# A graph network's message pass: three of four chunks multiplied on ScalarE and one on VectorE, instead of two and two

**Trace summary.** How to read it: one execution, slowest core, us unless ns; L and a number is a source line. 1 busy time by engine, 2 the same in 40 slices (tenths; PEclk the granted TensorE clock), 3 DMA queues, 4 the chain that set the end, 5 groups by cost and what they waited for, 6 DMA issues and landing times. The chain is left out here.

```text
span 9165.9 us, 178640 instructions
## 1 busy us (share of the span) xinstructions
PE 7585.8 (83%) x42663; PEld 3591.6 (39%) x42663; DVE 5705.2 (62%) x15055; ACT 3291.9 (36%) x7108; POOL 5517.7 (60%) x5563
## 2 busy tenths in 40 slices
PE   4788888888888888888888659999998399999981
PEld 3333333333333333333333534444444244444441
DVE  5899999999999999999999661111111311111114
ACT  2566666666666666666666340000000200000002
POOL 0666666666666666666666127666665176666650
PEclk9788888888888888888888879999999699999995
DMA  5666666666666666666666548777778387777782
GB/s 199 184 208 201 205 208 206 201 202 208 205 196 208 207 206 200 206 208 205 198 207 210 188 154 256 250 243 242 251 241 209 117 265 249 249 255 253 248 215 96
DMA packets 1012555, 1938.65 MB, mean 212 GB/s; under 512 B 243126, under 2 KB 845487, under 8 KB 998320
## 3 DMA queue, kind: packets, MB, share of 16 engines
q1 hardware_dynamic: 687702, 1145.09, 36.9%
q0 software_dynamic: 266496, 757.95, 29.7%
q10 hardware_dynamic: 57920, 30.22, 1.1%
HBM read 1536.63 MB, written 396.02 MB: 211 GB/s over the span
## 5 line engine op out<-in xcount | busy, mean ns | idle before, releaser
L564 POOL DMA_INDIRECT msg_rows<-table,msg_idx x3232 | 3301.3, 1021 | 1557.2 <-issue 896.1
L1076 PE MATMUL conv_ps_dense<-conv_adj,split 128*128 128x484 bf16 x14112 | 3028.8, 373 | 169.7 <-DMA conv_adj<-counts 76.3
L1041 POOL DMA_INDIRECT conv_rows<-conv_table,conv_idx x2304 | 2197.9, 954 | 1570.5 <-issue 742.3
L609 PE MATMUL msg_ps_count<-msg_code_marks,msg_row_marks 128*128 128x363 bf16 x6666 | 1599.7, 363 | 761.0 <-DVE msg_code_marks L751 566.5
L869 ACT ACTIVATE msg_counts<-msg_ps_count 128x363 bf16<-128x363 f32 x3333 | 1541.7, 503 | 1683.7 <-PE msg_ps_count L609 1349.9
L1076 PEld LDWEIGHTS conv_ps_dense<-conv_adj,split 128*128 128x128 bf16 x14112 | 1351.3, 97 | 1720.5 <-issue 179.0
L593 PE MATMUL msg_ps_sum<-msg_hid,msg_onehot 128*64 128x257 f32 x6464 | 1803.4, 415 | 12.0 <-ACT msg_hid L858 12.0
L1099 DVE TENSOR_TENSOR cols<-cols,conv_ps_dense 128x11 f32 x2112 | 352.5, 167 | 1942.5 <-DVE cols L1099 1290.3
L653 DVE TENSOR_TENSOR msg_rows<-msg_rows,msg_ps_e 128x576 f32<-128x576 f32 x1616 | 1205.8, 746 | 187.3 <-PE msg_ps_e L581 168.2
L1675 ACT ACTIVATE cols<-cols,colc 128x896 f32<-128x896 f32 x28 | 29.1, 1041 | 3546.8 <-DVE cols L1682 3546.8
L609 PEld LDWEIGHTS msg_ps_count<-msg_code_marks,msg_row_marks 128*128 128x128 bf16 x6666 | 530.5, 103 | 1866.3 <-issue 1020.6
(11 more groups left out here) (211 smaller groups left out, 3279.9 us busy)
## 6 DMA issues: line engine op xcount, KB each, us to landing
conv_adj<-counts SPq DMA_DIRECT2D x1344, 423.5 KB
counts<-msg_counts SPq DMA_DIRECT2D x101, 2964.5 KB, 11.6
msg_ea_t<-in_ea_t SPq DMA_DIRECT2D x408, 128.0 KB
msg_ea_n<-in_ea_n SPq DMA_DIRECT2D x408, 128.0 KB
msg_rows<-table,msg_idx POOLq DMA_INDIRECT x3232, 3.0
conv_rows<-conv_table,conv_idx POOLq DMA_INDIRECT x2304
msg_window<-acc SPq DMA_DIRECT2D x404, 64.2 KB
acc<-msg_window SPq DMA_DIRECT2D x404, 64.2 KB
```

What stands on the lines that cost most here:

```text
L564: nc.gpsimd.indirect_dma_start(rows[:, k, t, :], None, m["table"], bass.IndirectOffsetOnAxis(idx[:, k * TG + t:k * TG + t + 1], axis=0)).t ...
L609: ins = nc.tensor.matmul(ps_count[:, n % 2, 0:MW], row_marks[:, 2 * p + j, :], code_marks[:, p - PAIRS_OF[k][0], j, c * MW:(c + 1) * MW], ...
L1041: nc.gpsimd.indirect_dma_start(rows[:, r, t, :], None, m["conv_table"][layer], bass.IndirectOffsetOnAxis(idx[:, r * TG + t:r * TG + t + 1] ...
L1076: last = nc.tensor.matmul(ps_dense[k][:, 0:dense], m["split"][:, c * CH_B + b, q * D:(q + 1) * D], adj[:, n % A_RING, :, :, b * SW:(b + 1) ...
```

**Old kernel.**

- time, median of 3: 9133.37 us (9126.61 to 9138.29)
- profiled execution, its own time: 9167.65 us
- its span in the profile: 9165.9 us
- busy in the span: TensorE, VectorE, ScalarE, GpSimd: 7585.8, 5705.2, 3291.9, 5517.7 us
- busy from 3000 to 4500 us (in the message pass): the same four: 1252.98, 1416.18, 923.90, 1018.95 us
- granted TensorE clock from 3000 to 4500 us: 0.85

**Reference program.**

```python
row, col = (edge_index[0], edge_index[1])
msg_in = jnp.concatenate([x[row], edge_attr], axis=-1)
h = msg_in @ W1 + b1
h = jax.nn.gelu(_layernorm(h, g1, be1), approximate=False)   # (h - mu) * rsqrt(var + EPS) * gamma + beta
msg = h @ W2 + b2
agg = jax.ops.segment_sum(msg, col, num_segments=x.shape[0])
u = jnp.concatenate([x, agg], axis=-1) @ Wu + bu
u = jax.nn.gelu(_layernorm(u, gu, beu), approximate=False)
return u + x
```

**Modification.** One of the four chunks of each group is multiplied by `scale` on VectorE, and three by ScalarE, each with a `shift` on VectorE behind it. In the odd step the `shift` of chunk 1 stands behind the join of chunk 2, and the two `scale` of chunk 1 are gone. The loops over `range(DVE_CH * CHUNK)`, `range(DVE_CH, NC_CH)` and `range(DVE_CH * CHUNK, TG)` follow the constant.

```diff
@@ -37,7 +37,7 @@
 RING = 4
 CHUNK = 2
 NC_CH = TG // CHUNK
-DVE_CH = NC_CH // 2
+DVE_CH = 1
 D = 128
 ED = 32
 H = 256
@@ -791,9 +791,8 @@
                 join(s, i, k, 1)
                 scale(s - 2, kl, pair, 1)
                 place(s - 2, (k - 2) % RING)
-                scale(s - 2, kl, pair, 2)
                 join(s, i, k, 2)
-                scale(s - 2, kl, pair, 3)
+                shift(s - 2, kl, 1)
                 join(s, i, k, 3)
                 var_products(s, i, k)
                 if not isinstance(s, int):
```

**Forecast.** VectorE was taken to set the pace, 1416 of 1500 us busy. The tail's +0.56 us less 0 to 0.19 gave +0.37 to +0.56 a pair, times 202 +75 to +113, taken as +100: 9233 us, 8 in 10 between 9190 and 9268.

**After the run.** Change in run time: +1.6%.

The changed kernel takes 9280.6 us (median of 3 runs, 9277.11 to 9283.14) against 9133.37: ratio 1.0162, 95% interval 1.0138 to 1.0185. It is slower by 147 us, more than the 100 us forecast and above the range's 9268. The profiled execution before is one of 9167.65 us; the profiled one after took 9277.11.

A forecast was written before the change was run, and what follows sets the result against it.

The forecast's parts named there:

- 0.56 us more in the even step's tail: Even step: six ScalarE products end at 3021.36, so VectorE's row marks come at 3022.06 instead of 3021.50, 0.56 us later.
- pair of 24.4 us: Message pass: an even and an odd step together take 24.4 us, read between joins at 3000.95 and 3025.39, 202 times.
- nothing absorbs it, and it costs just itself: Later row marks also delay TensorE's counts, which already wait for them, so the 0.56 us counts in full, 202 times.
- the odd step saves 0 to 0.19 us: Odd step: two multiplies less and one shift more save VectorE 0.19 us, mostly lost waiting for TensorE in the even step.
- The even step's lighter work, another 0.19 us: Even step: VectorE's lighter work saves 0.19 us, counted in full only if the wait for ScalarE is absorbed.
- The other side that was named: TensorE, not VectorE's tail, closes the loop; the ScalarE wait is absorbed, 77 us go, 9057 us; chance of faster 0.07.

**Why the direction was right and the size too small.**

**The main cause.** The kernel got slower (9133.37 to 9280.6 us) because VectorE now waits for ScalarE at the one place of the loop where it has nothing else to do, and because that delay makes TensorE work longer at its lower clock. In the even step VectorE and ScalarE start together when the reciprocal root is done, and VectorE has nothing to do between its multiplies and its shifts. With three of four chunks on ScalarE the last shift waits for six ScalarE products. The stretch from VectorE's first multiply to the row marks behind the shifts grew from 2.77 to 3.21 us on average: 0.44 us for each pair of an odd and an even step (202 pairs), though VectorE has less to do. The code marks come as much later, and TensorE waits for them (566.5 us in total before, 654.6 after). With the split changed in the even step alone the kernel took 1.0149 of the time before (interval 1.0132 to 1.0166), nearly all of the whole change's 1.0162; with the row marks moved ahead of the shifts, so that the products are ready when the shifts come, 0.998 (0.9971 to 0.999), with ScalarE's load unchanged.

**Forecast: 0.56 us more in the even step's tail**, the stretch from the first multiply to the row marks. Right in mechanism, somewhat too large. Six products took 2.50 us and not 2.55, and the step from ScalarE's end to the shift took about 0.04 us and not 0.1: 0.44 on average. The forecast's pair of 24.4 us was one pair; 168 of them average 24.12, which its sum does not use.

**Forecast: nothing absorbs it, and it costs just itself (202 times its length).** This is the step that failed: the sum has no term for what the delay does to TensorE's matmuls behind it. A delay here costs more than itself. The kernel before with one spare VectorE instruction ahead of the tail, a pure delay of 0.40 us a pair or 81 us, took 1.015 of the time before (1.0133 to 1.0167), 137 us. The changed kernel's 0.44 x 202 = 89 us of tail became 132 us in the profiled pass and 147 in the median. What was added lies in a run of matmuls behind TensorE's idle gap, from the odd step's second batch of edge products to the even step's third join. There TensorE works almost without a pause (0.3 us idle in every one of these kernels), and the run took 12.51 us before, 13.01 after, 12.98 with the spare instruction. TensorE stood at 1.2 GHz for 4.98, 5.86 and 5.87 us of it. Pair by pair within one kernel the run's length follows the time at 1.2 GHz with a slope of 0.60 (before, correlation 0.97), 0.49 (after) and 0.53 (with the spare instruction, 0.99 in both): about 10 us of work at 2.4 GHz plus half of the time at 1.2. Length less half of the time at 1.2 GHz is 10.01, 10.08 and 10.05 us. So 0.88 us more at the lower level gives 0.44 of the 0.50 us.

The Trainium skill, "TensorE: Matmul & The Clock Gate", has this under "Part 1: The HAM clock gate": "the default state is throttled, and activity releases the throttle". The trace agrees as far as it goes: TensorE was mostly idle (0 of 2.66 us busy in one pair of the changed kernel) ahead of the fall to 0.50. The same page of the Trainium skill, under "Terms", prices time at half rate at time x (1 - K/N), half of it here; by that rule, as an estimate, 0.88 us costs 0.44. The measured slopes of 0.49 and 0.53 agree; the 0.60 of the kernel before is somewhat above it.

Against the 0.50 us stand 0.32 us by which the run starts sooner behind the row marks (5.19 to 4.87). ScalarE's evictions waited 306.7 us in total for the store of the counts before and 73.9 after; the store takes about the same time (11.6 and 11.0 us from issue to landing), and the longer loop hides it. The pairs bear this out: in every second one, where the first eviction behind a store falls, the run started 5.71 us behind the row marks before and 5.06 after, in the others 4.68 in both. So: 0.44 + 0.50 - 0.32 = 0.62 us a pair, and the pair did grow from 24.12 to 24.74 us.

The two misses of size went against each other: with the tail as it was, 0.44 us, and nothing else changed, the forecast's own sum would have been +51 to +89 us, still further from 147. That +100 came as near as it did is partly luck.

**Forecast: the odd step saves 0 to 0.19 us.** The saving is there and brings nothing. With the split changed in the odd step alone the ratio was 0.9997 (0.9987 to 1.0006). The even step's third join waits for TensorE's product, and what VectorE saves ahead of it turns into that wait: VectorE's waits for these products went from 168.2 to 200.9 us in total. The forecast's +100 allowed for some of it; the end of the term that counts nothing was the right one. The even step's lighter work, another 0.19 us, shows only where VectorE does not wait: with the row marks moved, first multiply to first code marks took 4.11 us, against 4.30 before and 4.75 after.

**The other side that was named**, that TensorE closes the loop and a longer tail is absorbed, is refuted by the spare instruction: VectorE delayed by 0.40 us made the pair 0.62 us longer (24.74). What the store's wait gave back (the run started 0.24 us sooner behind the row marks) was less than what the matmul run added (0.47).

**What stays open.** That the idle gap ahead sets how long the clock stays low is inferred from the delay alone bringing more of it (6.97 to 7.68 us a pair), and from less of it when 20 spare matmuls filled part of the gap (5.20). A kernel without any stretch at 1.2 GHz was not obtained, so the clock's share of the distance was not removed. With the spare matmuls in both, the two kernels still stood 97 us apart, at 3.90 and 4.85 us of lower clock in the run. Nor was it tested why the clock stays low for longer. Whether moving the row marks would speed up the kernel before was not tested either.

**What to carry to other kernels.**

Work moved from the busy engine to the idle one was worth less than nothing here, because the busy engine needs the result at once. Ask at each place whether there is other work between the start of the partner and the first use of its product; here moving 1.4 to 1.67 us of independent work into that place took the whole loss away. And where an engine's delay opens an idle gap on TensorE, take the granted clock of the matmuls behind that gap into the price: here a delay of 0.40 us a pair cost 137 us instead of 81.

**What the chip showed beyond that.**

Three kernels with different work but nearly the same delay in the same place (0.44, 0.45 and 0.40 us a pair) took the same time for the pass to within 1.1 us of each other: the changed kernel 4977.5, the one with the split changed in the even step alone 4976.4, the kernel before with the spare instruction 4977.4. TensorE's clock fell once in every one of the 168 pairs of each, on average 3.0 to 3.1 us behind the row marks. That the loop's pace settled against these changes of the clock is a guess that no run tested. The forecast's sum takes no account of how long the matmuls take; the time of the same run of matmuls went from 11.62 us (before, 0.83 of the clock granted) to 14.03 (with the spare instruction, 0.71) in the stretches looked at.
